# A re-timed step table for one software-pipelined phase, and fifteen constant loads issued from another queue

**Profiler page.** How to read it: one execution, slowest core, us unless ns; L and a number is a source line. 1 busy time by engine, 2 the same in 40 slices (tenths; PEclk the granted TensorE clock), 3 DMA queues, 4 the chain that set the end, 5 groups by cost and what they waited for, 6 DMA issues and landing times. The chain is left out here.

```text
span 2289.0 us, 44262 instructions
## 1 busy us (share of the span) xinstructions
PE 1994.3 (87%) x14601; PEld 1440.8 (63%) x14601; DVE 1331.5 (58%) x4494; ACT 1171.7 (51%) x2507; POOL 779.3 (34%) x973
## 2 busy tenths in 40 slices
PE   5699999999999999999998878888876459999986
PEld 4366666666666666666666546656554349999973
DVE  2365565556556655565566645777766625555547
ACT  2376666566666665665666324555644224444434
POOL 0012221222122212221223221234787745555556
PEclk8799999999999999999999885798877579999995
DMA  3642441244134513440350124342321277777654
GB/s 101 123 72 28 70 71 38 34 70 70 33 40 70 94 30 43 70 69 27 47 88 11 34 70 83 86 92 49 80 57 37 76 247 234 231 228 228 200 157 129
DMA packets 113846, 207.06 MB, mean 90 GB/s; under 512 B 23060, under 2 KB 47510, under 8 KB 112968
## 3 DMA queue, kind: packets, MB, share of 16 engines
q1 hardware_dynamic: 100632, 182.97, 36.0%
q0 software_dynamic: 10176, 17.09, 2.3%
q10 hardware_dynamic: 2816, 4.16, 0.6%
HBM read 147.53 MB, written 64.66 MB: 93 GB/s over the span
## 5 line engine op out<-in xcount | busy, mean ns | idle before, releaser
L733 ACT ACTIVATE tower_prob<-tower_prob,tower_negmax 128x386 f32<-128x386 f32 (+1 forms) x768 | 390.5, 556 | 312.0 <-DVE tower_negmax L943 311.4
L943 DVE CUSTOM_DVE_ANT_0 tower_prob<-seam_sbank,tower_band 128x386 f32<-128x386 f32 (+1 forms) x768 | 346.1, 488 | 138.7 <-PE seam_sbank L496 133.3
L534 PEld LDWEIGHTS seam_tbank<-sh_ident,tower_prob 128*128 128x128 f32 x1920 | 226.3, 142 | 131.0 <-issue 81.0
L534 PE MATMUL seam_tbank<-sh_ident,tower_prob 128*128 128x128 f32 x1920 | 283.0, 278 | 23.5 <-DVE seam_probT L968 21.3
L789 ACT ACTIVATE seam_probT<-seam_tbank 128x384 f32<-128x384 f32 (+1 forms) x576 | 227.5, 430 | 123.6 <-PE seam_tbank L534 121.3
L2186 POOL DMA_INDIRECT scratch_yt<-experts_y,experts_rows x190 | 186.7, 983 | 183.6 <-DVE experts_y L2329 151.1
L473 PE MATMUL seam_dbank<-tower_oxT,tower_w 96*128 96x512 f32 x384 | 190.9, 621 | 14.7 <-ACT tower_oxT L778 14.7
L496 PE MATMUL seam_sbank<-seam_k_st,seam_q_st 49*128 49x386 f32 (+1 forms) x768 | 160.1, 411 | 30.0 <-POOL seam_k_st L684 16.3
L2244 PE MATMUL experts_ybank<-experts_w,experts_hid 128*128 128x128 f32 x1520 | 185.1, 275 | 0.0
L2232 PE MATMUL experts_hbank<-experts_zT,experts_w 128*128 128x256 f32 x760 | 181.5, 382 | 1.1 <-ACT experts_zT L2268 1.1
L2277 ACT ACTIVATE experts_hid<-experts_hbank,experts_w 128x256 f32<-128x256 f32 x190 | 79.8, 471 | 193.9 <-PE experts_hbank L2232 193.9
(11 more groups left out here) (329 smaller groups left out, 3441.0 us busy)
## 6 DMA issues: line engine op xcount, KB each, us to landing
experts_w<-ew SPq DMA_DIRECT2D x95, 578.0 KB, 4.0
scratch_qk<-seam_qk SPq DMA_DIRECT2D x64, 384.0 KB, 4.7
seam_q_st<-scratch_qk SPq DMA_DIRECT2D x96, 192.0 KB, 8.3
seam_k_st<-scratch_qk SPq DMA_DIRECT2D x96, 192.0 KB, 11.6
experts_rows<-scratch_zs SPq DMA_DIRECT2D x95, 132.0 KB
scratch_kq<-seam_qk SPq DMA_DIRECT2D x8, 1024.0 KB, 4.3
experts_res<-scratch_yt SPq DMA_DIRECT2D x8, 1024.0 KB, 7.9
seam_q_st<-scratch_kq SPq DMA_DIRECT2D x48, 128.0 KB, 4.3
```

What stands on the lines that cost most here:

```text
L534: mm = pe.transpose(bank[:, jb * P:jb * P + P], prob[:, hg % PR, at + jb * P:at + jb * P + P], ident[:, :])
L733: act.activation(prob[:, hg % PR, 0:width(i)], prob[:, hg % PR, 0:width(i)], ACT.Exp, bias=negmax[:, hg % PR:hg % PR + 1], scale=-1.0).the ...
L943: scores.copied(dve.tensor_tensor_reduce(prob[:, hg % PR, 0:width(i)], bank[:, 0:width(i)], band[:, BAND_AT[i]:BAND_AT[i] + width(i)], sca ...
```

**Starting point.**

| what | value |
|---|---|
| time, median of 3 (lowest to highest) | 2294.82 us (2290.77 to 2305.46) |
| the profiled execution, its time / span | 2290.77 us / 2289.0 us |
| block of `induce` with steps from 24 on | about 1366 to 1850 us of the span |
| busy over the whole span: PE / DVE / ACT / POOL | 87% / 58% / 51% / 34% |
| GpSimd's indirect row writes in `induce` | 128, first 1586.1 us, last 1845.9 us |

**Reference program.**

```python
logits = ln(x, gf, betaf) @ Wc.T + bc            # 512 x 128 per sequence
h = layernorm(logits)
# _mab(q, k, v, p):
x = q + _mha(_ln(q), _ln(k), _ln(v))
return x + gelu(_ln2(x) @ l1w.T + l1b) @ l2w.T + l2b
# used twice: h1 = _mab(ind, h, h, a1) (128 rows), h2 = _mab(h, h1, h1, a2) (512 rows)
# then the gate: layer norm, 4 groups and 8 experts in each, two of each by top_k
sc = jax.nn.softmax(v, axis=-1)
```

**Patch.** Many constants of the table are moved. The chain of the first attention block after its output (O1_T to K2) gets places two steps apart, and the stores and loads of the second block's stacks move up to right behind K2. The normalisations, transposes and the gate of the second block move to smaller places, and the gate's parts, which shared few steps, are spread over 108 to 117. The indirect writes move from places 118 to 133 to 120 to 135, which adds two steps to the phase. The fifteen loads move from ScalarE's queue to SyncE's, ahead of its first step.

```diff
-        O1_OUT, O1_ROWS, O1_T, Y1, Y1_NORM, Y1_T = 22, 24, 26, 28, 31, 34
-        UP1, DOWN1, R1_NORM, UK, K2, K2_STORE, Q_STACK, K2_STACK = 36, 38, 39, 42, 43, 50, 49, 55
-        S2, M2, T2, V2 = (57, 59, 61, 63), 64, (69, 71, 73, 75), (72, 76)
-        O2_OUT, O2_ROWS, O2_T, X2, X2_BIAS, Y2 = (73, 77), (75, 79), 82, 70, 79, 83
-        Y2_MOM, Y2_NORM, Y2_SUM, Y2_T = 84, 93, 85, 95
-        UP2, DOWN2, Z_NORM, X5_NORM, Z_ROWS, Z_T = (99, 100), 103, 106, 106, 108, 110
-        GATE, GATE_1, GATE_2, Z_COPY, GATE_EXP, RANK, COEF, SLOT, STORE = 114, 115, 115, 119, 116, 117, 117, 117, 124
-        SCATTER = range(118, 134)
+        O1_OUT, O1_ROWS, O1_T, Y1, Y1_NORM, Y1_T = 22, 24, 26, 28, 30, 32
+        UP1, DOWN1, R1_NORM, UK, K2, K2_STORE, Q_STACK, K2_STACK = 34, 36, 38, 40, 42, 43, 44, 45
+        S2, M2, T2, V2 = (56, 58, 60, 62), 64, (69, 71, 73, 75), (73, 77)
+        O2_OUT, O2_ROWS, O2_T, X2, X2_BIAS, Y2 = (74, 78), (76, 80), 82, 78, 80, 84
+        Y2_MOM, Y2_NORM, Y2_SUM, Y2_T = 86, 89, 87, 93
+        UP2, DOWN2, Z_NORM, X5_NORM, Z_ROWS, Z_T = (98, 99), 101, 103, 105, 104, 106
+        GATE, GATE_1, GATE_2, Z_COPY, GATE_EXP, RANK, COEF, SLOT, STORE = 108, 109, 111, 112, 114, 115, 116, 117, 120
+        SCATTER = range(120, 136)
...
         @block.sync
         def _(sp):
+            sp.dma_start(wout[:, :, :], a["wout"]).then_inc(wout_in, 16)
+            for dst, src in ((l1, "l1"), (l1b, "l1b"), (l2, "l2")):
+                sp.dma_start(dst[:], a[src]).then_inc(ffn_in, 16)
+            for dst, src in ((count, "count0"), (gcols, "gcols"), (grows, "grows"), (wgate, "wgate"), (rank, "rank"),
+                             (upper, "upper"), (ids, "ids0"), (steps, "steps"), (tri, "tri"), (origin, "count0"),
+                             (bidx, "iota")):
+                sp.dma_start(dst[:], a[src]).then_inc(late_in, 16)
             step = on_sync(sp)
...
         @block.scalar
         def _(act):
-            act.dma_start(wout[:, :, :], a["wout"]).then_inc(wout_in, 16)
-            for dst, src in ((l1, "l1"), (l1b, "l1b"), (l2, "l2")):
-                act.dma_start(dst[:], a[src]).then_inc(ffn_in, 16)
-            for dst, src in ((count, "count0"), (gcols, "gcols"), (grows, "grows"), (wgate, "wgate"), (rank, "rank"),
-                             (upper, "upper"), (ids, "ids0"), (steps, "steps"), (tri, "tri"), (origin, "count0"),
-                             (bidx, "iota")):
-                act.dma_start(dst[:], a[src]).then_inc(late_in, 16)
             step = on_scalar(act)
```

**Forecast.** The prediction took TensorE as nearest the limit before the indirect writes and GpSimd as the limit later; gains of 8 + 10 - 2.5 + 1 = 16.5 us gave 2278 us, with a range from 2250 to 2302 us.

**Outcome.** Change in run time: +1.1%.

The changed kernel takes 2326.43 us (median of four, 2325.11 to 2329.42) against 2298.4 us before (median of four, 2290.77 to 2305.46): a ratio of 1.0112, with a 95% interval of 1.0089 to 1.0135. It is slower by 28 us. The profile before is of an execution of 2290.77 us, the fastest of the four, and the profile after of one of 2327.63 us; a length read from a profile is that of one execution.

The account below looks back on a forecast made before the run.

Parts of the forecast that it names:

- the slow case: Block: earlier waits in in-order engines and SyncE's load burst cost 3 us per item, about 2302 us; chance 0.07 (slower by over 1%).
- Places two steps apart let TensorE find its operands ready: From 1380 to 1600 us: 4 us gained in each 60 us, less what VectorE takes back; 8 us in all.
- an extra gain: Block: more than the forecast gain if closer-packed TensorE work also raised its clock; no size given.
- In the later part I take 10 of the 15 us.: 1620 to 1800 us: second feed-forward and gate stand earlier against the writes, removing 10 of about 15 us of GpSimd waits.
- The two added steps cost about two writes, 2.5 us.: Indirect-write phase: the two steps added to it cost about two writes, a loss of 2.5 us.
- 1 us gained: Block start: fifteen loads leave ScalarE, held 8.9 us; most returns as a wait behind SyncE, leaving 1 us gained.
- Its first mechanism: Slow case, block: earlier places are earlier waits in each in-order engine; part of 3 us per item over 8 items.
- Its second: Slow case, right behind K2: SyncE's burst of stack loads holds up other loads; part of 3 us per item.

Follow-up runs that it names:

- the run with less idle time: The changed kernel with RANK moved from 115 to 116 and UP2 from 98, 99 to 99, 100: 2336.13 us against 2298.22 us before, ratio 1.0173.

**Why the prediction was wrong.**

The prediction was 2278 us, faster than before; the time is 2326.43 us against 2298.4 us, slower by 1.12% (0.89 to 1.35%). It lies outside the range of 2250 to 2302 us, and above the slow case named, 2302 us.

In what follows the block is the part of the middle phase with steps from 24 on, read from its first instruction to the last indirect write in one profile of each kernel: 479.6 us before and 502.8 us after. Place p of item m falls on step p + 16m. In steps 112 to 160 all stages of the pipeline are in flight.

**What bounds the block.** For the part ahead of the first writes the prediction named TensorE, at a clock of 0.83 to 0.86, and GpSimd for the later part. The second is right: from step 176 to the last write it took 134.61 us before and 134.59 us after. The first is true of the busy shares, but the step from a busy share to a gain was not.

**"Places two steps apart let TensorE find its operands ready": 8 us gained.** This is the step that failed. The stretch read for it (1440 to 1560 us) was not the one that decides: up to step 112, where it ends, the block took 3.1 us more. The time went in steps 112 to 160, where the same 709 or 710 matmuls took 116.2 us before and 136.35 us after, 20.1 us more. TensorE was idle for 20.4 us there before and for 29.8 us after, so it found its operands or its banks ready less often and not more.

The main cause of the loss is the new order of the items' pieces on the engines, which the table makes. With only the first attention block's places changed the kernel took 2330.53 us, and with only the places of the second block, the gate and the writes 2351.17 us, both against 2299.9 us before, so either half of the table loses by itself. Together, with the loads moved as well, they lose less than either alone, 28 us. A loss that lay in the spacing within one item would hardly shrink so; the halves meet on the engines only as pieces of different items, 16 steps apart, since each engine runs the pieces of all items in program order, and three PSUM banks, taken in turn, serve most of their products and transposes. One constant moved by three steps in the kernel before, and nothing else, cost 14.9 us (2313.16 us against 2298.22 us). The fifteen loads moved alone cost nothing that can be measured (2299.63 us against 2299.9 us); that they cost nothing beside the new table is not shown by a run, but 16 steps into the block the changed kernel was only 0.9 us late.

Which meetings cost the time is not settled. The trace shows three kinds of parts in steps 112 to 160: TensorE's waits for banks or scores that VectorE reads late (3.4, 3.3 and 2.7 us at a time), VectorE operations that run beside GpSimd's work (four of them together 3.88 us instead of 1.11), and a lower clock of TensorE. None was shown to be the cause by itself. With GpSimd's passes over the rows moved out of the way of the gate's normalisation (x5) the kernel took 2331.81 us, and with two bank waits undone 2336.13 us, both no better than the change.

The Trainium skill, page "SBUF — State Buffer", section "Who interferes with whom", says that VectorE and GpSimd share a pair of ports, that a `tensor_scalar` can be in a mode that takes it, and that whichever issues first holds the pair for its whole instruction while the other is fully blocked. The trace agrees that such an operation ends with GpSimd's: of the four x5 operations, the first took 1111 ns and ended 0.1 us after a GpSimd operation did, and the last took 2335 ns (340 ns alone). That last one began under an indirect write and ended 0.1 us after the pass over the rows that followed the write, so it was held past one GpSimd instruction and through the next; the third, begun under the same write, took 332 ns.

**Clock.** A higher clock was mentioned as an extra gain if TensorE's work were packed closer. It went the other way: the mean granted clock of steps 112 to 160 fell from 0.83 to 0.73, and TensorE's busy time for the same matmuls rose by 10.7 us. In nine of the ten kernels profiled, before and changed among them, busy time times mean clock is between 76 and 80 us (74.9 in the tenth), so the growth of busy time goes with the clock. It is not shown to be half of the loss. With the passes over the rows moved, the clock was 0.78 and TensorE busy for 4.8 us less than in the changed kernel, yet the stretch took 135.9 us, for idle time grew by 4.3 us. Nor is it shown that the waits bring the clock down. It was at 0.83 in 20 us with a 3.38 us wait and at 0.50 in the next 20, but the run with less idle time had the lower clock, 0.69. No run changed the clock alone.

**"In the later part I take 10 of the 15 us."** The stretch read for it (1620 to 1800 us) held 81 writes and not about 89, so it had some 17 us of such waits by the same sum. The mechanism was half right. At step 176 the changed kernel was 23.3 us late, counted from the start of the block, and the last item's slots were ready only 15.8 us late: the gate gained 7.5 us. The last item's writes still began 22.2 us late, 0.3 us behind the end of the item ahead's, because GpSimd was already at its pace. With the writes put back to places 118 to 133, where they stood before, this part took 132.2 us instead of 134.6: the term of 10 us measured 2.4.

**"The two added steps cost about two writes, 2.5 us."** Right: with the writes back at 118 the block was 2.1 us shorter, and its part from step 176 on 2.4 us. So the later part as a whole gained nothing.

**"1 us gained" by the loads.** The direction was right and the size too small: moved alone they made the block 3.9 us shorter, and the whole time does not resolve that. ScalarE begins its work 7.8 us earlier in the changed kernel, and SyncE pays for it as was said, with the key-stack store 7.1 us after the block's start instead of 0.1 us.

**The slow case.** Its direction was right; a time slower by over 1% had been given a chance of 0.07. Its first mechanism, earlier places as earlier waits in in-order engines, is of the kind that the traces show. Its second, SyncE's burst of stack loads, is not seen: no row of TensorE's waits in steps 112 to 160 names a load. Its price was 3 us per item, 24 us over all items; the loss came instead within 48 steps, with 12.2, 5.0 and 2.9 us in three times 16.

**What to carry to other kernels.**

In a software pipeline of in-order engines judge a table of places by what meets in one period (here 16 steps: places that leave the same remainder share a step), over every engine and every shared bank, and not by the spacing within one item alone. Read the stretch in which all stages are in flight, between pieces that keep their step. Split the difference into idle time and busy time at the granted clock, but do not take either part for a cost before a run has shown that the length follows it. A table of this kind is tuned as a whole: test the halves of a change apart, and expect their effects not to add.

**What the runs showed of the hardware.**

- VectorE normalisations from SBUF to SBUF (128x128 f32, `TENSOR_SCALAR`), 340 ns alone, took up to 2335 ns each while GpSimd ran a row of elementwise operations and indirect writes with gaps of at most 0.2 us; beside indirect writes alone, with 0.3 us between them, the same operation kept its 340 ns (in the kernel before, at 1590.83 us).
- The same 709 or 710 matmuls (steps 112 to 160) took 95.8 us at a mean granted clock of 0.83 in the kernel before and 114.7 us at 0.67 with only the second half of the table changed, where the two programs differ by the order of the work alone.
- A higher clock did not shorten the stretch: with 0.78 instead of 0.73, and 4.8 us less busy time of TensorE, it took 135.9 us instead of 136.35.
- Fifteen small loads kept ScalarE from its first work for 8.9 us when it issued them itself; issued by SyncE they delayed SyncE's next store by 7.1 us.
